# Reordering inside one pipeline step of the last phase: second norm's scaling, turned rows, expert combining, stack loads

**Profile.** One profiled execution on the slowest core, in us unless ns is written; L12 is line 12 of the kernel. 1 busy time (PEld: TensorE's weight loads), 2 busy tenths in 40 slices (PEclk: granted clock), 3 DMA queues, 4 the chain that ended last, 5 costly groups with the idle time before them and its releaser, 6 DMA issues.

```text
span 1788.8 us, 31034 instructions
## 1 busy us (share of the span) xinstructions
PE 1629.7 (91%) x9842; PEld 1262.4 (71%) x9843; DVE 844.0 (47%) x1935; ACT 798.5 (45%) x1577; POOL 506.8 (28%) x829
## 2 busy tenths in 40 slices
PE   5789999999749999999999986899989999999998
PEld 4556666666428888888888864677767777777766
DVE  5578878888640000000000334556555555665543
ACT  3456666676512222222222325555545555555431
POOL 1235555555530000000000314444324333332000
PEclk7899999999969999999999998999999999999999
DMA  6565555565442122121222253333323333332100
GB/s 164 166 165 145 134 134 145 129 149 145 168 147 67 54 85 85 35 85 41 85 91 78 76 133 94 75 89 81 87 71 85 80 89 80 87 92 64 34 10 14
DMA packets 132651, 171.55 MB, mean 96 GB/s; under 512 B 15360, under 2 KB 108576, under 8 KB 131760
## 3 DMA queue, kind: packets, MB, share of 16 engines
q1 hardware_dynamic: 109728, 118.92, 26.1%
q0 software_dynamic: 12736, 41.43, 6.9%
q10 hardware_dynamic: 10064, 9.70, 1.6%
HBM read 108.37 MB, written 57.43 MB: 93 GB/s over the span
## 4 chain that ended last, share of the span: by engine, by line
PE 69%; DVE 6%; issue 6%; DMA 6%; ACT 3%; POOL 2%; SPq 2%; ACTq 0%; DVEq 0%; POOLq 0%
PE ps L1110 14%; PE ps L1162 12%; PE ps L1123 7%; PE ps L1242 6%; PE ps L1096 6%; PE ps L799 5%; PE ps L921 4%; PE ps L897 3%; PE ps L907 3%; PE ps L936 2%; PE ps L1222 2%; DMA xt<-in_xT 1%; PE ps L956 1%; DMA oT<-oT 1%; SPq L472 1%
## 5 line engine op out<-in xcount | busy, mean ns | idle before, releaser
L1646 DVE TENSOR_REDUCE mx<-ps 128x2 f32<-128x512 f32 x512 | 350.3, 690 | 153.6 <-PE ps L897 127.0
L1325 ACT ACTIVATE pr<-ps 128x512 f32<-128x512 f32 x512 | 298.2, 598 | 138.1 <-PE ps L907 120.6
L1162 PE MATMUL ps<-xnT,ew 128*128 128x256 f32 x1024 | 249.2, 388 | 23.2 <-issue 14.2
L1110 PE MATMUL ps<-hid,ew 128*128 128x256 f32 x1152 | 255.5, 380 | 2.0 <-ACT hid L1415 1.9
L1841 DVE TENSOR_TENSOR ey<-ps,eb 128x512 f32<-128x512 f32 x36 | 24.9, 692 | 472.6 <-PE ps L1123 472.6
L897 PE MATMUL ps<-Kst,Qst 96*128 96x256 bf16 x1024 | 203.3, 282 | 39.9 <-DMA Qst<-qk_parts 23.7
L1110 PEld LDWEIGHTS ps<-hid,ew 128*128 128x128 f32 x1152 | 216.0, 190 | 31.9 <-ACT hid L1415 3.9
L1162 PEld LDWEIGHTS ps<-xnT,ew 128*128 128x128 f32 x1024 | 186.8, 192 | 62.2 <-issue 25.0
L907 PE MATMUL ps<-Qst,Kst 120*128 120x256 bf16 x1024 | 199.4, 277 | 16.5 <-ACT pr L1325 14.9
L897 PEld LDWEIGHTS ps<-Kst,Qst 96*128 96x128 bf16 x1024 | 88.9, 100 | 126.6 <-DVE mx L1646 38.2
L1415 ACT ACTIVATE hid<-ps,c 128x256 f32<-128x256 f32 x144 | 59.5, 472 | 204.7 <-PE ps L1096 198.6
(11 more groups left out here) (262 smaller groups left out, 2203.6 us busy)
## 6 DMA issues: line engine op xcount, KB each, us to landing
qk_parts<-parts SPq DMA_DIRECT2D x64, 384.0 KB, 2.9
Kst<-qk_parts SPq DMA_DIRECT2D x64, 192.0 KB
Qst<-qk_parts SPq DMA_DIRECT2D x64, 192.0 KB
ex<-expert_in SPq DMA_DIRECT2D x37, 256.0 KB, 2.7
expert_out<-ey ACTq DMA_DIRECT2D x36, 256.0 KB, 2.1
Kst<-qk_parts SPq DMA_DIRECT2D x64, 128.0 KB
Qst<-qk_parts SPq DMA_DIRECT2D x64, 128.0 KB
ew<-in_W POOLq DMA_DIRECT2D x16, 512.0 KB, 6.1
```

What stands on the lines that cost most here:

```text
L1110: last = mm(bank(2 + m, 0), w2[:, k, m * P:m * P + P], hid[:, 0, k, :], start=k == 0, stop=k == MB - 1)
L1162: last = mm(bank(b, u), Wgu[:, k, lo:lo + P], n2T[:, k, :], start=k == 0, stop=k == KB - 1)
L1325: go(pr[:, h % 8, :, :].rearrange("p a s -> p (a s)"), bank(T_BANK + h % 2), ACT.Exp, scale=SCALE).then_inc(a.exp_done, 1)
L1646: v.reduce_max(mx[:, :, h], two(S_BANK + h % 2), axis=AX).then_inc(a.s_max, 1)
```

**Starting point.**

| what | before |
|---|---|
| median of 3 runs | 1790.55 us |
| profiled execution, its own time | 1790.33 us |
| its span | 1788.8 us |
| TensorE busy | 1629.7 us, 91% |
| VectorE busy | 844.0 us, 47% |
| ScalarE busy | 798.5 us, 45% |
| GpSimd busy | 506.8 us, 28% |
| mean granted TensorE clock | 0.966 of full speed |
| TensorE busy from 1190 to 1300 us | 107.50 of 110 us |

**Task.**

```python
# end of block 3: each row takes its two expert results
x = x + jnp.einsum('bseh,bse->bsh', out_e, cw)            # combine
# block 4
def _tc_rmsnorm(x, t, gw, gb, bw, bb):
    inv_rms = jax.lax.rsqrt(jnp.mean(x * x, axis=-1, keepdims=True) + EPS)
    return g * x * inv_rms + b                            # g, b from cond_256
q = (x @ Wq.T).reshape(B, L, H, dh)                       # k, v alike; H = 16
attn = jnp.einsum('blhd,bmhd->bhlm', q, k) / scale
o = jnp.einsum('bhlm,bmhd->blhd', softmax(attn), v).reshape(B, L, D)
x4 = x + o @ Wo.T
n2 = _tc_rmsnorm(x4, t, g2w, g2b, b2w, b2b)               # the second norm
y = x4 + silu(n2 @ gate_w.T) * (n2 @ hid_w.T) @ out_w.T   # hidden 1024
```

**Change tried.** In each step of the last phase: VectorE scales the rows of the second norm (`scaled(x4, x4r, rr4)`) right behind the head maximum of slot 11, ahead of the normalising stages and the combining; combining moves from slots 10 and 11 to slots 11 and 12 behind normalising, `pick` to slot 12, the squares of the combined rows on ScalarE to slot 13, and their scaling to slot 15. On TensorE the four transposes of the scaled rows in slot 12 stand ahead of the last eight down products of run i-3, no longer behind them. In the sync engine's queue the loads of the first half of the next run's stacks stand ahead of the load of the `x2` rows.

```diff
--- before.py
+++ after.py
@@ -587,14 +587,14 @@
                 if i.has(1) and not i.is_(0):
                     for w in (1, 0):
                         parts_store(C, i.at(1), w)
+                if i.past(1) and i.has(1):
+                    for w in (1, 0):
+                        stack(C, i.at(1), 0, w)
                 if i.has(3):
                     r = i.at(3)
                     if r.past(1):
                         sp.wait_ge(x3_half, r.n)
                     sp.dma_start(x2, rows_of(x2_d, r)).then_inc(x2b_in, 16)
-                if i.past(1) and i.has(1):
-                    for w in (1, 0):
-                        stack(C, i.at(1), 0, w)
                 if i.has(-1):
                     close_up(C, i.at(-1), 0)
                 if i.has(-3):
@@ -1230,6 +1230,13 @@
                         else:
                             pe.wait_ge(C.high_cut, 4)
                         maxima(C, i, 0, LO_BANK)
+                    if h == 12 and i.has(-2):
+                        if i.has(0):
+                            pe.wait_ge(C.m_cut, i.n * 2 + 1)
+                        else:
+                            pe.wait_ge(act_done, (i.n - 2) * HB)
+                        pe.wait_ge(xr4_done, i.n - 1)
+                        turn_rows(x4r, LO_BANK, tr4_made)
                     if h in (9, 10, 11, 12) and i.has(-3):
                         if h == 9:
                             pe.wait_ge(act_done, (i.n - 2) * HB - 4)
@@ -1249,13 +1256,6 @@
                         else:
                             pe.wait_ge(C.high_cut, i.n * 2 + 4)
                         values(C, xt[:, i.par], w3at, HI_BANK)
-                    if h == 12 and i.has(-2):
-                        if i.has(0):
-                            pe.wait_ge(C.m_cut, i.n * 2 + 1)
-                        else:
-                            pe.wait_ge(act_done, (i.n - 2) * HB)
-                        pe.wait_ge(xr4_done, i.n - 1)
-                        turn_rows(x4r, LO_BANK, tr4_made)
                     if h == 13 and i.has(-2):
                         if i.has(0):
                             pe.wait_ge(C.v_cut, i.n + 1)
@@ -1490,7 +1490,7 @@
                             last = go(V[i.par][:, t, :, 0:HD],
                                       bank(HI_BANK, t).rearrange("p (h d) -> p h d", h=H), ACT.Copy)
                         last.then_inc(C.v_cut, 1)
-                    if h == 12 and i.has(2):
+                    if h == 13 and i.has(2):
                         squares(x3r[i.at(2).four], ss, x3_done, i.n + 3, sq3_done, i.at(2))
                     if h == 12 and i.has(-2):
                         r = i.at(-2)
@@ -1937,19 +1937,19 @@
                         if r.past(1):
                             dve.wait_ge(x34_done, r.n)
                         v.tensor_tensor(x4[:, :, :], two(HI_BANK), x3r[r.four], ALU.add).then_inc(x4_done, 1)
-                    if h in (10, 11) and i.has(2):
-                        combine(i.at(2), h - 10)
-                    if h == 11 and i.has(3):
-                        pick(i.at(3))
-                    if h in (10, 11, 12) and i.has(-1):
-                        for stage in {10: (0,), 11: (1, 2), 12: (3,)}[h]:
-                            normalise(C, i.at(-1), 0, stage)
                     if h == 11 and i.has(-2):
                         r = i.at(-2)
                         dve.wait_ge(rr4_done, r.n + 1)
                         if r.past(1):
                             dve.wait_ge(tr4_made, r.n)
                         scaled(x4, x4r, rr4).then_inc(xr4_done, 1)
+                    if h in (10, 11, 12) and i.has(-1):
+                        for stage in {10: (0,), 11: (1, 2), 12: (3,)}[h]:
+                            normalise(C, i.at(-1), 0, stage)
+                    if h in (11, 12) and i.has(2):
+                        combine(i.at(2), h - 11)
+                    if h == 12 and i.has(3):
+                        pick(i.at(3))
                     if h == 13 and i.has(-3):
                         r = i.at(-3)
                         dve.wait_ge(y_made, r.n + 1)
@@ -1959,7 +1959,7 @@
                         v.scalar_tensor_tensor(yo[:, :, :], two(PV_BANK + 1), 0.5, x34[r.par], ALU.mult,
                                                ALU.add).then_inc(y_done, 1)
                         dve.wait_ge(y_done, r.n + 1)
-                    if h == 14 and i.has(2):
+                    if h == 15 and i.has(2):
                         rows_normed(i.at(2))
                     if h in (13, 14, 15) and i.has(-2):
                         gated(i.at(-2), h - 13, LO_BANK + h % 2)
```

**After the run.** Faster: a run takes 1.5% less time than it did.

The changed kernel takes 1763.27 us (median of 4 runs, 1760.63 to 1765.66) against 1790.24 us before; the ratio is 0.9851, 95% interval 0.9837 to 0.9866. That is 27.0 us or 1.5% less. The profiled execution, the fastest of the four, took 1760.63 us, with a span of 1758.4 us and a mean granted clock of 0.971.

A forecast was written before the change was run, and what follows sets the result against it. TensorE was taken to bound the last phase; gains of 13.5 us from gaps, 5 us in step 2 and 3 us in step 1 sum to 21.5 us, hence 1769 us, 8 times in 10 between 1762 and 1779 us.

The forecast's parts named there:

- the gap of about 1 us in each step goes: Slot 12, before the first gate product: down products cover ScalarE's modulation, removing 13.5 of 14.2 us idle over 16 times.
- the transposes of step 2 start 5 us earlier: Step 2, second norm: their 6.4 us wait for scaling behind a late combining shrinks, gaining about 5 us.
- the stack load of step 1 is worth 3 us: Step 1: scores wait 9.0 us for a load issued behind x2 and its combining wait; reordering counted as 3 us.
- the loads ahead of x2 matter in step 1 only: Sync engine's queue: the forecast counted the stack loads' wait behind x2 only at the start, as 3 us.
- The risk that the late gather holds TensorE at the head maxima: Next step's start: GpSimd's late gather costs some 2 us in 14 steps, about 1797 us; called unlikely, slower given 0.03.
- the steady term: Last phase, idle time ahead of first gate products: 13.5 us of 14.2 us counted as gain.

**Why the prediction came out as it did.**

The main cause of the 27 us, with some 17 of them: in each step of the last phase ScalarE's modulation of the second norm's turned rows, 1.02 us, is now hidden under eight down products, so TensorE no longer stands idle ahead of the first gate product. A steady step takes 41.15 us and not 42.38. It needs several things at once:

- The transposes must stand ahead of the down products. With VectorE's and ScalarE's parts of the change alone the idle time ahead of the gate products stayed (14.0 us over 16 times).
- The scaled rows must be there early. With only the transposes moved, the idle time just moved ahead of them (0.86 us in a steady step, 1785.2 us in all).
- ScalarE must be free. With the whole change but the squares one slot earlier, ahead of the modulation, the gate product waited 1.75 us (1790.3 us).
- The stack loads must not stand behind the load of x2, which waits for the combining. With the whole change but for that, the scores waited for stack loads 44.2 us over 12 times from step 1 on (1817.6 us).

Two kernels that would complete the proof were not run: the whole change with only TensorE's order as before, and with only the scaling as late as before.

Point by point, with lengths taken between the products that turn the head maxima, which stand in slots 1 and 10 of each step of the pipeline:

- That the gap of about 1 us in each step goes, counted as 13.5 us: right in mechanism, small in size. The wait of the first gate product fell from 14.2 us over 16 times to 0.8 us once, but counted from start to start a step of the loop gained 1.23 us. From the start of the last score product to that of the gate product it was 1.38 us before (1356.83 to 1358.21) and 0.23 us after (1340.58 to 1340.81), and from there to the next score 1.80 and 1.72 us. In the steps that are written out behind the loop it was 1.0 us. Twelve steps gave 13.5 us; the step in which the loop begins anew and the last two hold about 1.2, 1.1 and 1.4 us more of the same kind. That is 17.2 us in all, in place of 13.5, and the term of the forecast that was mis-sized most.
- That the transposes of step 2 start 5 us earlier, because the scaling no longer stands behind a late combining: right. The stretch from slot 10 of step 2 to slot 1 of step 3 fell from 24.28 to 19.20 us, by 5.1 us. With combining left in slots 10 and 11 it fell by 1.1 us alone. The queue and ScalarE have a part in it too: without the queue's reordering, and with the squares one slot earlier, it was longer than before (25.52 and 24.41 us).
- That the stack load of step 1 is worth 3 us: the direction was right, the size was too small. The wait fell from 9.0 to 3.0 us and the stretch from slot 10 of step 1 to slot 1 of step 2 by 5.4 us; with the queue's part alone it fell by 7.1 us. Not only did the load go out sooner, it also landed faster: 11.4 us from the end of its issue to the score before (1095.58 to 1106.94), 7.1 us with the queue's part alone (1093.03 to 1100.17). Whether that is because other copies no longer shared the DMA engines with it was not tried.
- That the loads ahead of x2 matter in step 1 only: this is the step that the forecast had wrong. It weighed a later combining by GpSimd's gather alone and not by the queue. The x2 load waits for the first combining, and the queue is one program in order, so what stands behind x2 waits as well. Before, the last stack load of a steady step was out at 1355.41 and the scores came at 1365.55, 10.1 us later. Such a load took 7.8 to 11.0 us, from the end of its issue to the score, where the scores waited for it in the kernel without the queue's part: there was hardly any slack for a combining one slot later. With everything but the queue's part the kernel is 54 us slower than with it. The forecast was spared by the change having this part, and in this it was lucky. The Trainium skill, page "DMA: Bandwidth & Descriptors", section "Anatomy of one DMA — SWDGE (gpsimd) path", says that the DMA engines don't wait on semaphores and that any such wait happens on the issuing sequencer, before dispatch. The runs agree for the sync engine's queue, 1817.6 us against 1763.3 us by the place of one waiting load. The last stack load of the steady step before, and the score product:

```profile
1354.09 1.32 SPq L455 DMA_DIRECT2D Qst<-qk_parts  x3
```

```profile
1365.55 0.38 PE L897 MATMUL ps<-Kst,Qst 96*128 96x256 bf16 x2
```

- The risk that the late gather holds TensorE at the head maxima: it did not in the steady steps. The gather ended at 1348.72, GpSimd's next piece began at 1348.74 and ended at 1350.14, and TensorE took its result at 1351.68, with 1.5 us to spare. At the end of step 1 it did, once, for 0.65 us; the chain into that product runs back through the gather to the later combining. The stretch at the end of step 1 took 14.69 us, against 13.06 us both with the queue's part alone and with combining left in slots 10 and 11. So the later combining costs 1.6 us there, which is why the whole change gained 5.4 us in it and the queue's part alone 7.1 us. The product in the profile after:

```profile
1107.16 0.37 PE L929 MATMUL ps<-identb,mp 128*24 128x128 bf16 x2 [0.65 <-POOL mp L672]
```

Summed with the sizes found, 17.2 + 5.1 + 5.4 is 27.7 us, against 27.0 us between the medians. The forecast of 21.5 us was short by 3.7 us in the steady term and by 2.4 us in step 1; its range, 1762 to 1779 us, held the time near its lower end. The two profiled spans differ by 30.4 us. To the 27.7 us they add about 3.1 us in the step in which the loop begins anew and 1.8 us in the last step, and take off the 2.1 us by which the profiled run after was late at the start. The clock is part of both additions. Behind the restart of the loop, and again in the last output projection (1.97 us after, 3.64 us before), the granted clock was at its lower level in the profile before and not in the one after. The stretch with the restart, one row for each trace, first before and then after (busy time of TensorE, its weight loads, VectorE, ScalarE and GpSimd, the granted clock, the DMA share, GB/s):

```profile
1285.00:1370.00 85.00, 78.14 (x493) 60.01 (x482) 45.45 (x94) 39.44 (x80) 32.38 (x52) 0.96 0.33 83
```

```profile
1285.00:1370.00 85.00, 80.26 (x527) 61.90 (x525) 50.40 (x103) 44.40 (x86) 32.11 (x52) 1.00 0.33 82
```

The stretch from slot 1 to slot 10 of that step, 21.28 us in the other steps, took 28.24 us before, 24.90 us after, and 27.4 to 28.6 us in the four kernels with parts of the change in which the stack loads came in time. Whether the change favours the higher clock or this execution had luck stays open; it was the fastest of the four executions, 2.6 us below their median.

**What to carry to other kernels.**

A piece that only waits for another engine's short answer should have work of its own between the question and the answer; look for it among the pieces right before it. But a swap on one engine pays in full only if every engine in that answer is rearranged with it: here TensorE's part alone gave 5 us, VectorE's and ScalarE's alone cost 17 us, and together with the queue's they gave 27 us. In a queue that holds loads with waits in one order, ask for each load what stands behind it, and measure how long it takes to land before moving the event that it waits for.

**What the runs showed of the hardware.**

The six loads that fill the first half of a run's two stacks (768 KB) took 6.9 to 11.9 us from the end of their issue to the score that waits for them, over all kernels here, and their issue alone some 3.3 us (1.97 and 1.36 us); the store of 384 KB ahead of them landed in 2.8 us.

ScalarE stood still for 7.27 us before and 6.73 us after at the point where its four-step loop starts again, with nothing in the profile to wait for. TensorE soon ran out of work: from 1315.2 to 1324.7 us before it was busy for 4.69 of 9.50 us, from 1302 to 1311 us after for 4.69 of 9.00 us. Why ScalarE stops there isn't shown. In the chain before (start, duration, what):

```profile
1315.30 0.06 ACTq L117
1315.35 7.27 issue
1322.63 0.07 ACTq L117
```

Behind it the gate products of TensorE ran at the lower of its two clock levels (1.2 GHz, a granted clock of 0.50) before and at the higher one (2.4 GHz, 1.00) after, first before and then after:

```profile
1324.75 3.78 PE ps L1162 x8
```

```profile
1311.03 2.01 PE ps L1162 x8
```

The stretch ahead of these products was much alike in both traces: score, gate and value products, and then 4.7 us before and 3.9 us after with two pairs of score products and idle time for the rest. The Trainium skill, page "TensorE: Matmul & The Clock Gate", section "What's actually happening", says that the throttled state is the default one and that activity lifts the throttle. The profile before agrees, with 3.78 us for eight products until 1328.5 and 1.73 us from 1331.1 on, while the profile after shows that a pause of the same kind need not lower the clock.
